# Gated attention block on one core: the first row maxima and shift rows moved into the projection part, the last batch's parts handled later

## Chip, core and metric

One core of a Trainium2 chip. The metric is the device time of one execution in microseconds (us); below it is given as the median of three runs. All times inside an execution are counted from its first instruction.

## What is computed

`x` has 8 batches of 512 positions and 128 channels. The reference is, cut short:

```python
xn = _layernorm(x, axis=-1)
s = _L0_attn_ref(xn, w_qkv, w_proj, b_proj)      # 16 heads of 8, RoPE on Q and K, causal, softmax, projection
g = _silu(_L0_ffn_ref(xn, w_gate, w_up, w_down))  # silu(xn @ wg.T) * (xn @ wu.T), then @ wd.T; weights int32 / 127
x = x + s * g
```

Everything is float32. Scores are `Q K^T / sqrt(8)` with -1e9 above the diagonal.

## The kernel before

The kernel writes out, for each of the five engines, its own stream of instructions, joined by semaphores. The order of work is the order of these streams; no scheduler stands between.

**Part one, batches 0 to 7.** For each batch b TensorE runs `transpose_in(b)` (L773), `down(b - 1)` (L781) and `products(b)`: three pairs of `gate` (L794) and `up` (L797) matmuls, two `qk` matmuls (L803, L805) and the v matmuls (L808). ScalarE makes the silu of each gate (L481), copies the transposed input (L470), stores v (L494) and the outer gate (L474). VectorE multiplies (`hidden`, L640) and turns Q and K: `ropc` (L652), `rops` (L654), their sum `roped` (L657). So that bfloat16 matmuls give float32 scores, the turned rows are split in three bfloat16 parts: `high_parts` (ScalarE, L486), `rest_of` (VectorE, L645), `mid_parts` (ScalarE, L490), `low_parts` (POOL, L370: `rest` minus the middle part). SyncE writes each batch's parts to a scratch in HBM with nine DMAs (`write_parts`, L287 and L289). TensorE's batches 2 to 7 and VectorE's are loops; POOL's and SyncE's are too.

**Part two, attention.** The 16 heads are four groups of four; a step (b, g) handles one group of one batch. `load_aug` (L301, four DMAs) brings a group's rows from the scratch into `QA` and `KA`. A row maximum is needed before the exponentials, as a shift. It is made two steps ahead, in five tiles: `max_tile` on TensorE (masks by L853, scores by L857, into one of two pairs of PSUM banks, `m_ps0` and `m_ps1`), `row_max` on VectorE (L730, L732 and L733, L735). POOL's `shift_parts` (L391 to L397) splits the maxima in three, TensorE transposes them (`transpose_shift`, L886), ScalarE copies them to `mT` (`copy_shift`, L532), and SyncE puts them into `QA` (L313, two DMAs). Then `exp_tile` (L834) makes the shifted scores, ScalarE the exponentials (L556), POOL masks the diagonals (L423), TensorE multiplies with V (`values`, L875).

Because the maxima run two steps ahead, the attention begins with two steps that have no exponentials, (-1,2) and (-1,3), which make the maxima of groups 0 and 1 of batch 0. Between them each engine does the last batch's leftovers (`tail`), and SyncE writes the last parts after (-1,3). SyncE's DMAs all stand in one queue: a load that stands behind a write is issued after it.

`m_ps0` is also banks 3 and 4, into which part one puts `up` 1 and `gate` 2; `m_ps1` (banks 5 and 6) holds `gate` 0, `up` 0 and then `qk`.

Of the kernel before, what the change touches and what calls it, by code (L numbers as in the profile page):

```python
# [27 lines left out]
PREPARED = 12  # L28
EPS = 1e-5
# [23 lines left out]
def attn_ffn_block(nc, x, w_qkv, w_proj, b_proj, w_gate, w_up, w_down,  # L53
# [13 lines left out]
    with ctx:  # L67
# [132 lines left out]
        def there(b, item):  # L200
            kind, g, k = item
            if kind == "exp":
                return exists(b, g)
            if kind == "shift":
                return exists(b, g + 1)
# [51 lines left out]
        def _(sp):  # L257
# [45 lines left out]

            def step(b, g):
                if not isinstance(b, int) or b >= 0:
                    load_aug(b, g + 3)
                if exists(b, g + 1):
                    gn = g + 1
                    wait_apart(sp, mt_copied, b * NG + gn + 1, wi_in, 48)
                    wait_apart(sp, e_done, b * (TILES * NG) + TILES * (gn - NG + 1), wi_in, 48)  # L310
                    for r in range(ROW_TILES):
                        first = HALF * r + SHIFT_ROW
                        sp.dma_start(QA[first:first + SHIFTS, gn % NG, :, :].rearrange("a h (i q) -> a (h i) q", q=P),  # L313
                                     mT[24 * r:24 * r + 24, gn % 2, :]).then_inc(shift_in[gn % 2], 16)
# [18 lines left out]
            with sp.Fori(1, B - 1) as b:  # L333
                write_parts(b)
            attention_steps(sp, step)
# [5 lines left out]
        def _(pool):  # L341
# [32 lines left out]
            low_parts(0)  # L374
            with pool.Fori(1, B - 1) as b:
                low_parts(b)

            def tail():
                low_parts(B - 1)

# [24 lines left out]
            def step(b, g):  # L405
                if g % 2 == 0 and exists(b, g):
# [32 lines left out]
            attention_steps(pool, step, tail)  # L439
# [3 lines left out]
        def _(act):  # L443
# [52 lines left out]

            def batch(b, first, final=False):
# [3 lines left out]
                gate(b, 0)  # L501
                if not first:
                    high_parts(b - 1)
# [19 lines left out]
            def tail():  # L523
                outer_gate(B - 1)
                high_parts(B - 1)

            def copy_shift(b, g):

                wait(act, mt_done, b * NG + g + 1)

                wait(act, shift_in[g % 2], b * 64 + 32 * ((g - 2) // 2 + 1))
                nc.scalar.activation(mT[:, g % 2, :], at("shift", (g - 1) % NG)[0:3 * GH * TB, 0:P // 2].bitcast(bf16),  # L532
                                     ACT.Copy).then_inc(mt_copied, 1)

# [6 lines left out]
            def step(b, g):  # L541
                for k in range(TILES):
# [14 lines left out]
                    if k == 2 and exists(b, g + 1):  # L557
                        copy_shift(b, g + 1)
# [4 lines left out]
                if isinstance(b, int) and b == -1 and g == 3:  # L563
# [6 lines left out]
            attention_steps(act, step, tail)  # L570
# [3 lines left out]
        def _(dve):  # L574
# [59 lines left out]

            def hidden(b, c):
# [12 lines left out]
            def rope(b):  # L648
# [5 lines left out]
                nc.vector.tensor_tensor(rops[:, ::-1, :], qk_at[:, :, :], sinT[:, :, :], ALU.mult).then_inc(turned, 1)  # L654
                wait(dve, turned, b * 2 + 2)
# [4 lines left out]
            def batch(b):  # L660
                hidden(b, 0)
# [3 lines left out]
                rope(b)  # L665

# [26 lines left out]
            batch(1)  # L693
            with dve.Fori(2, B) as b:
                batch(b)

            def tail():
                rest_of(B - 1)
# [22 lines left out]
            def row_max(b, g, t):  # L721
                n = b * (M_TILES * NG) + M_TILES * g + t
                wait(dve, m_done, n + 1)
                if t == 0:

                    wait(dve, msp_ready, b * NG + g - 1)
                top, src = rmax[:, g % 2, :, :, :], m_ps[(M_TILES * g + t) % 2]
                if t < 4:
                    if t < 2:
                        last = nc.vector.tensor_reduce(top[:, :, t, 3], src[:, :, :], AX.X, ALU.max)  # L730
                    else:
                        nc.vector.tensor_reduce(top[:, :, t - 2, 2], src[:, :, 0:384], AX.X, ALU.max)  # L732
                        last = nc.vector.tensor_reduce(top[:, :, t - 2, 0], src[:, :, 384:512], AX.X, ALU.max)  # L733
                else:
                    last = nc.vector.tensor_reduce(top[:, :, :, 1], src[:, :, :].rearrange("p r (h k) -> p r h k", h=2),  # L735
                                                   AX.X, ALU.max)
                last.then_inc(red_done, 1)

            def step(b, g):
                later = not isinstance(b, int)  # L740
                for t in range(M_TILES):
                    if exists(b, g + 2):
                        row_max(b, g + 2, t)
# [258 lines left out]
```

## Time and profile before

| | |
|---|---|
| median of 3 runs | 357.92 us (357.7 to 358.85) |
| the profiled execution | 357.83 us |
| its span, first to last instruction | 356.1 us |
| mean granted TensorE clock | 0.951 |
| TensorE matmuls busy | 319.6 us, 90% |
| VectorE busy | 277.6 us, 78% |
| ScalarE busy | 250.1 us, 70% |
| POOL busy | 155.8 us, 44% |
| chain that ended last | TensorE 61%, VectorE 10%, SyncE's DMA queue 5% |

The profile names engines PE (TensorE), PEld (its weight loads), DVE (VectorE), ACT (ScalarE), POOL and SP (SyncE); SPq is SyncE's DMA queue. A row of the timeline holds the start, the duration, the engine, the line, the operation with output and input, the number of instructions merged and, in brackets, the idle time before it with what ended it. Ends of matmuls are modelled, so where TensorE is packed the distance between starts tells more than a duration. A share of busy time is a mean over parts with different limits.

### The profile page before, as it was taken

What the parts mean: (1) busy time and instruction counts of PE and PEld (TensorE: products, weight loads), DVE (VectorE), ACT (ScalarE), POOL (GpSimd) and SP (SyncE); (2) the same over time, 40 slices, a digit from 0 to 9 for tenths busy, and PEclk for the clock granted to TensorE, in tenths of its full rate; (3) what the DMA queues carried; (4) which work ended last, traced back from release to release, by engine and by line L of the source; (5) the groups of instructions that cost most, each with busy time, mean ns of one, the idle gap of its engine ahead of it and who ended that gap; (6) DMA issues with size and microseconds to landing.
All of it is one profiled execution on the core that took longest, in us unless ns stands there. A gap on an engine that the chain in (4) does not pass through costs nothing.

```text
span 356.1 us, 11016 instructions
## 1 busy us (share of the span) xinstructions
PE 319.6 (90%) x3529; PEld 168.1 (47%) x3529; DVE 277.6 (78%) x396; ACT 250.1 (70%) x479; POOL 155.8 (44%) x326
## 2 busy tenths in 40 slices
PE   0699999999976669999999999999999999999882
PEld 0465566665652324444444545544543543544332
DVE  3797565675689739999999999999899899899112
ACT  1576664665632638898788888897887887888950
POOL 5000333203334414554484485385475465556550
PEclk9999999999995559999999999999999999999995
DMA  7900368665446721221231141132113113211002
GB/s 206 239 0 2 98 177 204 168 165 142 119 128 172 182 87 49 82 59 48 64 106 50 50 115 52 46 89 76 46 60 97 54 47 85 80 46 34 3 0 61
DMA packets 33951, 31.94 MB, mean 90 GB/s; under 512 B 5462, under 2 KB 27398, under 8 KB 33926
## 3 DMA queue, kind: packets, MB, share of 16 engines
q1 hardware_dynamic: 33174, 30.73, 32.0%
q10 hardware_dynamic: 752, 0.89, 0.9%
q8 instruction: 14, 0.23, 0.3%
q14 instruction: 11, 0.09, 0.1%
HBM read 16.53 MB, written 14.68 MB: 88 GB/s over the span
## 4 chain that ended last, share of the span: by engine, by line
PE 61%; DVE 10%; issue 9%; POOL 7%; SPq 5%; ACT 3%; DMA 3%; POOLq 1%; DVEq 1%
PE o_ps L875 14%; PE bank L834 9%; PE m_ps L857 7%; PE bank L781 5%; PE m_ps L853 4%; PE m_ps L794 3%; PE m_ps L797 3%; DVE rmax L730 3%; SPq L289 3%; POOL PT L423 3%; PE bank L910 2%; DMA PT<-in_w_down 2%; ACT PT L556 2%; PE bank L808 2%; PE m_ps L803 2%
## 5 line engine op out<-in xcount | busy, mean ns | idle before, releaser
L556 ACT ACTIVATE PT<-bank 128x512 f32<-128x512 f32 x320 | 169.9, 599 | 33.8 <-PE bank L834 32.1
L423 POOL TENSOR_SCALAR_AFFINE_SELECT PT<-PT 128x512 f32<-128x512 f32 x128 | 79.6, 637 | 87.3 <-ACT PT L556 87.3
L834 PE MATMUL bank<-QA,KA 51*128 51x384 bf16 (+3 forms) x512 | 101.7, 306 | 2.8 <-DMA QA<-mT 0.9
L875 PE MATMUL o_ps<-PT,Vb 128*32 128x512 f32 (+3 forms) x1024 | 89.3, 445 | 0.2 <-POOL PT L423 0.2
L857 PE MATMUL m_ps<-KA,QA 48*128 48x384 bf16 (+3 forms) x512 | 81.7, 311 | 0.0
L730 DVE TENSOR_REDUCE rmax<-m_ps 128x2 f32<-128x1024 f32 x64 | 75.5, 1220 | 6.4 <-PE m_ps L857 6.2
L853 PE MATMUL m_ps<-fall,pick 64*128 64x128 bf16 (+1 forms) x640 | 60.5, 214 | 9.2 <-DMA KA<-scratch 5.2
L732 DVE TENSOR_REDUCE rmax<-m_ps 128x2 f32<-128x768 f32 x64 | 61.1, 955 | 9.2 <-PE m_ps L857 7.8
L370 POOL TENSOR_TENSOR parts<-rest,parts 128x1024 f32 (+1 forms) x8 | 21.2, 2650 | 81.6 <-ACT parts L490 81.6
L834 PEld LDWEIGHTS bank<-QA,KA 51*128 51x128 bf16 x512 | 37.0, 95 | 41.3 <-ACT PT L556 13.7
L853 PEld LDWEIGHTS m_ps<-fall,pick 64*128 64x128 bf16 x640 | 31.0, 96 | 35.7 <-issue 17.3
L735 DVE TENSOR_REDUCE rmax<-m_ps 128x4 f32<-128x1024 f32 x32 | 39.0, 1219 | 1.2 <-PE m_ps L857 1.1
L857 PEld LDWEIGHTS m_ps<-KA,QA 48*128 48x128 bf16 x512 | 36.5, 98 | 0.0
L875 PEld LDWEIGHTS o_ps<-PT,Vb 128*32 128x32 f32 x1024 | 22.4, 108 | 26.4 <-issue 18.4
L640 DVE TENSOR_TENSOR PT<-m_ps,PT 128x512 f32<-128x512 f32 x16 | 11.1, 692 | 21.4 <-PE m_ps L797 16.5
L733 DVE TENSOR_REDUCE rmax<-m_ps 128x2 f32<-128x256 f32 x64 | 26.7, 416 | 0.0
L781 PE MATMUL bank<-wdT,PT 128*128 128x128 f32 x192 | 22.9, 276 | 0.1
L781 PEld LDWEIGHTS bank<-wdT,PT 128*128 128x128 f32 x192 | 22.1, 192 | 0.5 <-DVE PT L640 0.4
L532 ACT ACTIVATE mT<-bank 48x128 bf16<-48x128 bf16 x32 | 8.7, 272 | 16.0 <-PE bank L886 15.5
L794 PE MATMUL m_ps<-xnT,wgT 128*128 128x512 f32 x32 | 16.5, 598 | 1.0 <-ACT xnT L470 0.7
L717 DVE TENSOR_TENSOR rops<-bank,bias 128x512 f32<-128x512 f32 x8 | 5.5, 692 | 14.4 <-PE bank L910 14.4
L797 PE MATMUL m_ps<-xnT,wuT 128*128 128x512 f32 x32 | 16.3, 592 | 0.0
(88 smaller groups left out, 355.0 us busy)
## 6 DMA issues: line engine op xcount, KB each, us to landing
QA<-scratch SPq DMA_DIRECT2D x64, 96.0 KB, 2.4
KA<-scratch SPq DMA_DIRECT2D x64, 96.0 KB, 2.4
scratch<-parts SPq DMA_DIRECT2D x8, 384.0 KB, 3.8
scratch<-parts SPq DMA_DIRECT2D x16, 192.0 KB, 3.7
scratch<-parts SPq DMA_DIRECT2D x24, 128.0 KB, 2.6
x_all<-in_x SPq DMA_DIRECT2D x4, 512.0 KB, 9.0
scratch<-parts SPq DMA_DIRECT2D x8, 256.0 KB, 3.5
out_y<-rops SPq DMA_DIRECT2D x8, 256.0 KB, 2.4
```

Of the source, the lines that this page charges most:

```text
L423: nc.gpsimd.affine_select(out=blk, in_=blk, compare_op=ALU.is_ge, fill=0.0, base=0, pattern=[[0, GH], [1, P]], channel_multiplier=-1).then ...
L556: nc.scalar.activation(dst, src, ACT.Exp, scale=SCALE).then_inc(exp_done, 1)
L730: last = nc.vector.tensor_reduce(top[:, :, t, 3], src[:, :, :], AX.X, ALU.max)
L732: nc.vector.tensor_reduce(top[:, :, t - 2, 2], src[:, :, 0:384], AX.X, ALU.max)
L735: last = nc.vector.tensor_reduce(top[:, :, :, 1], src[:, :, :].rearrange("p r (h k) -> p r h k", h=2), AX.X, ALU.max)
L781: last = nc.tensor.matmul(bank[1][:, u * P:(u + 1) * P], hT[:, c, u * P:(u + 1) * P], wdT[:, c, :], start=(c == 0), stop=(c == HC - 1))
L794: nc.tensor.matmul(gate_at[c], wgT[:, c, :], xnT[:, :], start=True, stop=True).then_inc(gate_done, 1)
L797: nc.tensor.matmul(up_at[c], wuT[:, c, :], xnT[:, :], start=True, stop=True).then_inc(up_done, 1)
L834: last = nc.tensor.matmul(at("exp", g, k)[:, col:col + S - P * j], KA[at_row:at_row + rows, g, h // 2, P * j:P * (j + 1)], QA[at_row:at_ro ...
L853: nc.tensor.matmul(out, pick[rows, f, :], fall[rows, 0:out.shape[1], :], start=(f == 0), stop=False, skip_group_check=True)
L857: last = nc.tensor.matmul(dst[:, r, col:col + P * (i + 1)], QA[HALF * r:HALF * r + ROWS, slot, h, P * i:P * (i + 1)], KA[HALF * r:HALF * r ...
L875: last = nc.tensor.matmul(bank[O_BANK][32 * c:32 * c + 32, P * j:S], Vb[:, j, half, c, gl, :], PT[:, gg % 2, c, KEY_COL[j]:KEY_COL[j] + S ...
```

## The change

- The ten tiles of maxima of groups 0 and 1 of batch 0 are made inside part one. The table `EARLY` says which: tiles 0, 1, 2 in batch 3, 3 and 4 in batch 4, 5, 6, 7 in batch 5, 8 and 9 in batch 6. A batch has three places: after its second `qk` matmul (VectorE: between `rops` and `roped`), after its `down`, and after `up` 0 of the next batch. All go through `m_ps0`, so each waits for the reduction of the one before.
- In batch 7 the shift rows of group 0 are transposed into `m_ps0` after `up` 0, and TensorE waits for ScalarE's copy. POOL splits the maxima of groups 0 and 1 between `low_parts(5)` and `low_parts(6)`. SyncE puts the rows into `QA` ahead of `write_parts(6)`.
- The steps (-1,2) and (-1,3) are gone. The last batch's leftovers move into step (0,0): VectorE's `rest_of(7)`, ScalarE's `high_parts(7)` and `mid_parts(7)`; POOL's `low_parts(7)` and SyncE's nine writes of batch 7 move into step (0,1). SyncE's wait for all writes moves from step (0,0) to step (1,3).
- The loops over batches on TensorE and VectorE are written out.

```diff
+EARLY = {3: (0, 1, 2), 4: (3, 4), 5: (5, 6, 7), 6: (8, 9)}
...
-        def attention_steps(eng, step, tail=lambda: None):
-            step(-1, 2)
-            tail()
-            step(-1, 3)
+        def early(b, place):
+            return [divmod(n, M_TILES) for n in EARLY.get(b, ())[place:place + 1]]
...
+        def attention_steps(eng, step):
             for g in range(2 * NG):
                 step(g // NG, g % NG)
...
-                if isinstance(b, int) and b == 0 and g == 0:
+                if isinstance(b, int) and b == 1 and g == 3:
                     sp.wait_ge(parts_written, 144 * B)
-                if isinstance(b, int) and b == -1 and g == 3:
+                if isinstance(b, int) and b == 0 and g == 1:
                     write_parts(B - 1)
...
-            with sp.Fori(1, B - 1) as b:
+            with sp.Fori(1, B - 2) as b:
                 write_parts(b)
+            shift_rows(0, 0)
+            write_parts(B - 2)
             attention_steps(sp, step)
...
+                if isinstance(b, int) and b == 0 and g == 1:
+                    low_parts(B - 1)
...
+            low_parts(0)
+            with pool.Fori(1, B - 2) as b:
+                low_parts(b)
+            shift_parts(0, 0)
+            shift_parts(0, 1)
+            low_parts(B - 2)
+            attention_steps(pool, step)
...
                 gate(b, 0)
+                if final:
+                    copy_shift(0, 0, m_ps[0][:, 0, :])
                 if not first:
                     high_parts(b - 1)
...
+                    if k == 4 and isinstance(b, int) and b == 0 and g == 0:
+                        high_parts(B - 1)
...
                 nc.vector.tensor_tensor(rops[:, ::-1, :], qk_at[:, :, :], sinT[:, :, :], ALU.mult).then_inc(turned, 1)
+                for g, t in early(b, 0) if isinstance(b, int) else ():
+                    row_max(0, g, t, m_ps[0])
                 wait(dve, turned, b * 2 + 2)
...
             def batch(b):
+                for g, t in early(b - 1, 2):
+                    row_max(0, g, t, m_ps[0])
                 hidden(b, 0)
                 hidden(b, 1)
                 rest_of(b - 1)
                 hidden(b, 2)
                 rope(b)
+                for g, t in early(b, 1):
+                    row_max(0, g, t, m_ps[0])
...
                 last.then_inc(down_done, 1)
+                for g, t in early(b, 1):
+                    max_tile(0, g, t, m_ps[0])
...
                 for c in range(HC):
+                    if c == 1:
+                        for g, t in early(b - 1, 2):
+                            max_tile(0, g, t, m_ps[0])
+                        wait(pe, red_done, early_before(b))
+                        if b == B - 1:
+                            transpose_shift(0, 0, m_ps[0][:, 0, :])
+                            pe.wait_ge(mt_copied, 1)
...
+                for g, t in early(b, 0):
+                    wait(pe, h_ready, b * HC + 2)
+                    wait(pe, sg_stored, b * HC + 3)
+                    max_tile(0, g, t, m_ps[0])
                 wait(pe, sg_stored, b * HC + 2)
```

**TensorE, from `down` of one batch into the next batch's products.** Before, in the loop (L773 is the transpose of the input, L37 a register or a wait):

```order
L781 MATMUL bank<-wdT,PT 128x128 x11
L37 REGISTER_ALU [waits xnT_ready]
L794 MATMUL m_ps<-xnT,wgT 128x512 [waits turned]
L797 MATMUL m_ps<-xnT,wuT 128x512 [waits turned]
L794 MATMUL bank<-xnT,wgT 128x512 [waits v_stored]
```

Now, for `down` of batch 3 and the products of batch 4:

```order
L798 MATMUL bank<-wdT,PT 128x128 x11
L871 MATMUL m_ps<-fall,pick 128x64 [waits red_done]
L871 MATMUL m_ps<-fall,pick 128x64 x3
L875 MATMUL m_ps<-KA,QA 128x512 x2
L821 MATMUL m_ps<-xnT,wgT 128x512 [waits turned,xnT_ready]
L824 MATMUL m_ps<-xnT,wuT 128x512 [waits turned]
L871 MATMUL m_ps<-fall,pick 128x2x64 [waits red_done]
L871 MATMUL m_ps<-fall,pick 128x2x64 x3
L875 MATMUL m_ps<-KA,QA 128x384 x2
L875 MATMUL m_ps<-KA,QA 128x128 x2
L821 MATMUL bank<-xnT,wgT 128x512 [waits v_stored,red_done]
```

Two tiles of maxima have come in, and the second gate matmul (L821) has a wait for their reductions.

**VectorE, batch 3's turn and what follows it** (`ropc`, `rops`, `roped`, then the next batch's first product with the silu). Before:

```order
L652 TENSOR_TENSOR ropc<-m_ps,cosT 128x1024 [waits roped_ready,qk_done]
L654 TENSOR_TENSOR rops<-m_ps,sinT 128x2x512
L657 TENSOR_TENSOR roped<-ropc,rops 128x1024 [waits rest_ready,turned]
```

Now:

```order
L683 TENSOR_TENSOR ropc<-m_ps,cosT 128x1024 [waits roped_ready,qk_done]
L685 TENSOR_TENSOR rops<-m_ps,sinT 128x2x512
L657 TENSOR_REDUCE rmax<-m_ps 128x2 [waits m_done]
L690 TENSOR_TENSOR roped<-ropc,rops 128x1024 [waits rest_ready,turned]
L657 TENSOR_REDUCE rmax<-m_ps 128x2 [waits m_done]
L659 TENSOR_REDUCE rmax<-m_ps 128x2 [waits m_done]
L660 TENSOR_REDUCE rmax<-m_ps 128x2
L671 TENSOR_TENSOR PT<-m_ps,PT 128x512 [waits down_done,up_done,sg_stored]
```

One reduction now stands ahead of `roped`, and two more tiles' reductions ahead of the next batch's first product.

**SyncE's queue after its loop of writes.** Before, the loop ends with batch 6, and this follows (L313 shift rows, L287 and L289 the nine writes of batch 7, L301 the load of group 3):

```order
L313 DMA QA<-mT 3x8x128 [waits wi_in,mt_copied]
L313 DMA QA<-mT 3x8x128
L287 DMA scratch<-parts 64x6x512 [waits wi_in,lo_ready,parts_written]
L289 DMA scratch<-parts 64x3x512 x2
L287 DMA scratch<-parts 64x4x512
L289 DMA scratch<-parts 64x2x512 x2
L287 DMA scratch<-parts 64x2x512
L289 DMA scratch<-parts 64x512 x2
L301 DMA QA<-scratch 48x1024 [waits wi_in]
```

Now the loop ends with batch 5, the rows above stand there with batch 6's writes, and batch 7's stand here, after the copies of step (0,1) and before the load that step (0,3) uses:

```order
L309 DMA KA<-scratch 48x1024
L317 DMA QA<-mT 3x8x128 [waits wi_in,mt_copied]
L317 DMA QA<-mT 3x8x128
L295 DMA scratch<-parts 64x6x512 [waits wi_in,lo_ready,parts_written]
L297 DMA scratch<-parts 64x3x512 x2
L295 DMA scratch<-parts 64x4x512
L297 DMA scratch<-parts 64x2x512 x2
L295 DMA scratch<-parts 64x2x512
L297 DMA scratch<-parts 64x512 x2
L309 DMA QA<-scratch 48x1024 [waits e_done,wi_in]
```

The nine writes of the last batch have moved behind the loads of group 3 and of the next batch's group 0.

## Rows read from the trace of the kernel before

**Rows 1.** Timeline: gate 0 of batches 4, 5, 6; second qk and v of batch 6.

```profile
59.21 1.02 PE L794 MATMUL m_ps<-xnT,wgT 128*128 128x512 f32 x2
...
70.46 1.02 PE L794 MATMUL m_ps<-xnT,wgT 128*128 128x512 f32 x2
...
81.34 1.02 PE L794 MATMUL m_ps<-xnT,wgT 128*128 128x512 f32 x2
...
87.35 1.02 PE L805 MATMUL m_ps<-xnT,wqk 128*128 128x512 f32 x2
88.21 1.05 PE L808 MATMUL bank<-wqkv,xnT 128*128 128x128 f32 x8
```

**Rows 2.** Timeline of batch 6: VectorE's turn and POOL's `low_parts`.

```profile
88.41 1.23 DVE L652 TENSOR_TENSOR ropc<-m_ps,cosT 128x1024 f32<-128x1024 f32 x1 [0.94 <-PE m_ps L805]
...
89.55 1.22 DVE L654 TENSOR_TENSOR rops<-m_ps,sinT 128x1024 f32<-128x1024 f32 x1
...
90.80 1.22 DVE L657 TENSOR_TENSOR roped<-ropc,rops 128x1024 f32<-128x1024 f32 x1
...
91.28 2.73 POOL L370 TENSOR_TENSOR parts<-rest,parts 128x1024 f32 x1 [8.14 <-ACT parts L490]
```

**Rows 3.** Timeline: the first tiles of maxima and their reductions.

```profile
102.75 0.23 PE L853 MATMUL m_ps<-fall,pick 64*128 64x64 bf16 x4
...
103.04 0.22 PE L853 MATMUL m_ps<-fall,pick 64*128 64x64 bf16 x4
...
103.25 2.36 DVE L730 TENSOR_REDUCE rmax<-m_ps 128x2 f32<-128x1024 f32 x2 [0.34 <-PE m_ps L857]
...
105.52 0.95 DVE L732 TENSOR_REDUCE rmax<-m_ps 128x2 f32<-128x768 f32 x1
...
106.85 0.39 PE L853 MATMUL m_ps<-fall,pick 64*128 64x128 bf16 x4 [0.58 <-DVE rmax L733]
```

**Rows 4.** Timeline: POOL and VectorE at the same time, batch 4 and later.

```profile
69.15 2.14 POOL L370 TENSOR_TENSOR parts<-rest,parts 128x1024 f32 x1 [8.14 <-ACT parts L490]
...
69.85 2.52 DVE L657 TENSOR_TENSOR roped<-ropc,rops 128x1024 f32<-128x1024 f32 x1
...
109.04 1.22 DVE L645 TENSOR_TENSOR rest<-roped,parts 128x1024 f32<-128x1024 f32 x1
...
109.29 1.02 POOL L391 CAST msp<-rmax 128x16 bf16<-128x16 f32 x1 [4.40 <-DVE rmax L735]
```

**Rows 5.** Timeline: a transpose of shift rows and its copy.

```profile
111.43 0.29 PE L886 MATMUL bank<-idh,msp 128*32 128x128 bf16 x2 [1.54 <-POOL msp L397]
...
111.77 0.27 ACT L532 ACTIVATE mT<-bank 48x128 bf16<-48x128 bf16 x1 [7.23 <-PE bank L886]
```

**Rows 6.** Timeline: SyncE's queue, and the start of step (0,1).

```profile
105.19 0.65 SPq L287 DMA_DIRECT2D scratch<-parts  x1
...
113.56 1.71 SPq L313 DMA_DIRECT2D QA<-mT  x2
...
123.18 0.59 SPq L301 DMA_DIRECT2D QA<-scratch  x1
...
127.47 0.29 PE L853 MATMUL m_ps<-fall,pick 64*128 64x64 bf16 x4 [5.20 <-DMA KA<-scratch]
```

**Rows 7.** Timeline: shift copies of step (0,1); starts of steps (0,2) and (0,3).

```profile
132.13 1.48 SPq L313 DMA_DIRECT2D QA<-mT  x2
...
136.43 0.23 PE L853 MATMUL m_ps<-fall,pick 64*128 64x64 bf16 x4
...
142.91 0.23 PE L853 MATMUL m_ps<-fall,pick 64*128 64x64 bf16 x4
```

**Rows 8.** Windows of 1 us: busy time (instructions) per engine, granted clock, DMA share, GB/s.

```profile
105.00:106.00 1.00, 0.38 (x10) 0.23 (x8) 1.00 (x2) 0.00 (x0) 0.00 (x0) 0.96 0.00 0
106.00:107.00 1.00, 0.41 (x8) 0.15 (x6) 1.00 (x3) 0.00 (x0) 0.00 (x0) 0.50 0.44 103
...
133.00:134.00 1.00, 1.00 (x15) 0.61 (x15) 1.00 (x2) 0.99 (x2) 0.64 (x1) 0.88 0.03 6
```

More of the change, by code:

```diff
@@ L204, in there @@
             if kind == "shift":
-                return exists(b, g + 1)
+                return not (isinstance(b, int) and b < 0) and exists(b, g + 1)
             if kind == "sums" and g == 3:
@@ L521, in _ @@
             batch(B - 1, False, True)
[L523 to L533, printed above, removed]
+            outer_gate(B - 1)
             def copy_o(b, half):
@@ L568, in step @@
                     copy_o(b, 0)
-            attention_steps(act, step, tail)
+            attention_steps(act, step)
         @block.vector
@@ L633, in _, with row_max @@
                                         1.0, None, ALU.mult).then_inc(wT_ready, 1)
+            def row_max(b, g, t, src=None):
+                n = b * (M_TILES * NG) + M_TILES * g + t
+                wait(dve, m_done, n + 1)
+                if t == 0:
+                    wait(dve, msp_ready, b * NG + g - 1)
+                top, src = rmax[:, g % 2, :, :, :], src or m_ps[(M_TILES * g + t) % 2]
+                if t < 4:
+                    if t < 2:
+                        last = nc.vector.tensor_reduce(top[:, :, t, 3], src[:, :, :], AX.X, ALU.max)
+                    else:
+                        nc.vector.tensor_reduce(top[:, :, t - 2, 2], src[:, :, 0:384], AX.X, ALU.max)
+                        last = nc.vector.tensor_reduce(top[:, :, t - 2, 0], src[:, :, 384:512], AX.X, ALU.max)
+                else:
+                    last = nc.vector.tensor_reduce(top[:, :, :, 1], src[:, :, :].rearrange("p r (h k) -> p r h k", h=2),
+                                                   AX.X, ALU.max)
+                last.then_inc(red_done, 1)
             def hidden(b, c):
@@ L692, in _ @@
             invert(2, B, 2)
-            batch(1)
-            with dve.Fori(2, B) as b:
+            for b in range(1, B):
                 batch(b)
-            def tail():
-                rest_of(B - 1)
             def normalise(b, half):
@@ L743, in step @@
                         row_max(b, g + 2, t)
+                    if t == 2 and not later and b == 0 and g == 0:
+                        rest_of(B - 1)
                     if t == 2 and g == 1 and (later or b >= 1):
@@ L749, in step @@
                         projected(b - 1)
-            attention_steps(dve, step, tail)
+            attention_steps(dve, step)
             wait(dve, s_ready, B)
@@ L810, in products @@
                 last.then_inc(v_done, 1)
-            transpose_in(0)
-            products(0)
-            transpose_in(1)
-            down(0)
-            products(1)
-            with pe.Fori(2, B) as b:
-                transpose_in(b)
-                down(b - 1)
-                products(b)
-            down(B - 1)
             def exp_tile(b, g, k):
@@ L843, in max_tile @@
                 n = b * (M_TILES * NG) + M_TILES * g + t
-                wait(pe, red_done, n - 1)
+                wait(pe, red_done, n - 1 if dst is None else n)
                 slot = g % NG
@@ L878, in values, with transpose_shift @@
                 last.then_inc(pv_done, 1)
-            def transpose_shift(b, g):
-                if not exists(b, g):
-                    return
+            def transpose_shift(b, g, dst):
                 wait(pe, msp_ready, b * NG + g + 1)
-                wait_free(pe, b, "shift", g - 1)
                 for c in range(2):
-                    last = nc.tensor.transpose(at("shift", g - 1)[32 * c:32 * c + 32, 0:P // 2].bitcast(bf16),
+                    last = nc.tensor.transpose(dst[32 * c:32 * c + 32, 0:P // 2].bitcast(bf16),
                                                msp[:, 32 * c:32 * c + 32], idh[:, :])
@@ L916, in step @@
                 exp_tile(b, g, 0)
+                if isinstance(b, int) and b == 0 and g == 0:
+                    pe.wait_ge(g_stored, B)
                 exp_tile(b, g, 1)
@@ L921, in step @@
                 values(b, g - 1, 0)
-                transpose_shift(b, g + 1)
+                if exists(b, g + 1):
+                    wait_free(pe, b, "shift", g)
+                    transpose_shift(b, g + 1, at("shift", g))
                 exp_tile(b, g, 3)
@@ L947, in step @@
                     project(b)
+            transpose_in(0)
+            products(0)
+            transpose_in(1)
+            down(0)
+            products(1)
+            pe.wait_ge(pool_prep, PREPARED)
+            pe.wait_ge(mask_ready, 2)
+            for b in range(2, B):
+                transpose_in(b)
+                down(b - 1)
+                products(b)
+            down(B - 1)
             pe.wait_ge(turned, 2 * B)
```

61 lines of the change are left out of this document (21 added, 40 removed).

## Prediction

> **What bounds the kernel now.** I read the windows of 1 us first (where is the clock down?), then TensorE's timeline, then what it waited for, then SyncE's queue back from that wait. Until 102.75 us the kernel is in its first part (batches 0 to 7), and TensorE has no gap: gate 0 of batch 5, then of batch 6, starts at 70.46 and 81.34, so a batch costs 10.9 us of packed matmuls [rows 1]. Whatever is put on TensorE there, and whatever TensorE is made to wait there, lengthens the program one for one, unless it comes back later.
>
> From 102.75 on the bound is another. The eighth batch's `down` is done and the first row maxima begin [rows 3]. Step (0,1) of the attention, the first that needs the fourth group's rows, begins only at 127.47, after 5.20 us of waiting for `KA<-scratch` [rows 6]. That load stood in SyncE's one queue behind the nine writes of batch 6 (first at 105.19), the two shift copies of group 0 (113.56) and the nine writes of batch 7; its four issues begin at 123.18 [rows 6]. This is the place that the change aims at: the stretch from 102.75 to 127.47 is 24.7 us, set at its end by the queue and not by maxima. From step (0,2) on TensorE is packed again: (0,2) begins at 136.43, (0,3) at 142.91 [rows 7].
>
> **The ten tiles on TensorE.** A tile of maxima takes the place between two tile starts, 102.75 and 103.04, 0.28 us at the full clock [rows 3]; those with 128-column diagonals stream 768 columns for 640 and come to 0.32. Ten make 3.0 us, all on the path in part one.
>
> **The third tile of batches 3 and 5.** It shares the one pair of banks with `up` 1 and `gate` 2, and `gate` 1 of the next batch waits for its reductions. From tile to reduction 0.50 us pass (102.75 to 103.25), and from the 768-wide reduction to the next tile that waits for the pair 1.33 (105.52 to 106.85) [rows 3]. TensorE has 0.32 of this 1.83 as work, so it stands for 1.5 us, twice: 3.0.
>
> **The second tile (batches 3 to 6), and POOL.** This term rests on order. Count from the start of the second `qk` matmul (87.35). VectorE's `ropc` follows at +1.06, `rops` 1.14 later, then today `roped` [rows 2]. Now a reduction of 1.13 stands between, and `roped` would start at +4.47. POOL's subtraction `low_parts` starts 3.07 after the v matmuls (88.21 to 91.28) [rows 1, 2]; these move by one tile only, so it starts at +0.86+0.28+3.07 = +4.21. Today VectorE starts first by 0.48; after the change POOL would by 0.26. What that does stands in one batch of this trace: POOL started at 69.15 and took 2.14, `roped` started at 69.85 and took 2.52 instead of 1.22, ending 3.22 after POOL's start [rows 4, 2]. The other way round, POOL's small cast, begun 0.25 after VectorE's `rest`, took 1.02 and ended with it [rows 4]. The later of the two waits for the earlier.
>
> The Trainium skill ("SBUF — State Buffer", section "Who interferes with whom") has it that a VectorE instruction with two SBUF inputs and a GpSimd one that reads SBUF exclude each other whole, and that issue order decides who blocks; by that rule the exchange of order here costs VectorE its full turn, and had the two merely shared bandwidth the term would be far smaller. The trace agrees with the rule in both directions, 2.52 us against 1.22 and the cast's 1.02.
>
> So `roped` ends at +4.21+3.22 = +7.4, and the second tile's reduction reports at about +8.65. TensorE wants that report at +7.15: 0.86 for `qk` itself, 4.0 for v, transposes and `down` (from 88.21 to the next batch's gate 0, 81.34+10.88), 0.56 for two tiles, 1.72 for gate 0 and up 0, which are two of the 0.86 spacings. It waits 1.5 us, in four batches: 5.9. Without the exchange the report would come at +6.9 and cost nothing. These are the two ends, 0 and 5.9; I take 5.9, because the start times differ by 0.26 and the spacings repeat to a few hundredths.
>
> **The shift rows in batch 7.** After the last reduction POOL's four small operations are mostly done, if its `low_parts` ran first. Transposing and copying take 0.34 to the copy's start and 0.27 for it [rows 5], and TensorE waits for the copy: with two hand-overs 0.9. If `low_parts` starts late instead (no exchange), POOL ends 1.3 after TensorE asks: then 2.2. Against all this, one batch now runs 11.25 (59.21 to 70.46) instead of 10.88 [rows 1]; that 0.4 lies under the new waits and goes.
>
> **Delay D of part one:** 3.0+3.0+5.9+0.9-0.4 = 12.4 us. Unrolled loops on TensorE and VectorE I count at nothing: the loop's batches show no gap on TensorE, and VectorE's branches lie in its idle time. If code loading broke into TensorE it would add, and no row bounds that well; the unrolled attention steps after 136 show none.
>
> **What comes back.** Batch 6's parts still wait for v of batch 7, so they move with D: first write at 105.19+D. Nine writes take until 113.56+D, and now the load of group 3 is next. From its first issue to the step took 4.29 us (123.18 to 127.47) [rows 6]. Step (0,1) begins at 117.85+D instead of 127.47: 9.6 - D. Step (0,0) ends long before: between `down` and step (0,1) lie 15.1 us, and a step at the lower clock took 8.96 (127.47 to 136.43), to which the copies of batch 7's parts, each about a microsecond, are added on ScalarE and VectorE. So the whole removal of two early steps shows only through the queue.
>
> **What is lost again.** Batch 7's nine writes now stand behind the shift copies of step (0,1), issued 4.66 after its start (132.13) and 1.5 long [rows 7], and ahead of the load that step (0,3) wants. Writes 7.6 us (8.4 for batch 6, 7.8 for batch 7, the gaps within), load 4.3: the rows land 18.1 after the start of step (0,1). Step (0,3) began 15.4 after it. It waits 2.7, and TensorE, packed behind it, never gives it back.
>
> **Sum:** D - 9.6 + 2.7 = +5.5 us. The profiled execution is 357.83 us (span 356.1), level with the median of 357.92, so the forecast is 357.9+5.5 = **363.4 us**. About 0.3%, 1.1 us, is what can be told from no change.
>
> **Rivals.**
> *The clock falls inside part one.* The granted clock was 1.00 until about 105.9 and 0.50 from there (0.96, then 0.50), after three us of tiles that waited for reductions (TensorE busy 0.38 of the last one); it came back in the window 133 to 134, after five us of unbroken work [rows 8]. The waits above leave, in batches 4 and 6, three us with one tile of work in them. Price: step (0,1) at the lower clock (1.2 GHz) took 8.96, step (0,2) at 2.4 GHz 6.48 [rows 6, 7], so about 2.5 per fall: 365.9 with one, 368.4 with two. Against it: the gaps are isolated.
> *No exchange.* If POOL starts a third of a us later than I reckon, VectorE keeps its place: D is 3.0+3.0+2.2-0.4 = 7.8, and the sum +0.9: 358.8.
> *Faster: the queue's gain is kept.* If in addition batch 7's writes are through when step (0,3) wants its rows (they must be 2.7 us quicker, or the step that much later), the end comes 9.6-7.8 = 1.8 sooner: 356.1. It decides for faster wherever D stays under 9.6 with that wait gone. For it: the waiting load at 127.47 is real; against: nine writes took 8.4 and 7.8 us here.
> That the tiles and shift rows do not move is excluded by the order of instructions.
>
> **Chances.** Forecast 0.38, clock falls 0.24, no exchange 0.20, queue's gain kept 0.12, something unlisted 0.06, spread over all signs. No exchange lies at the edge of no change: a bit over half of it counts as same, the rest as slower. Together faster 0.13, same 0.15, slower 0.72. The range reaches from most of the faster case to two falls of the clock: 356.9 to 368.4; the forecast's own range is 361 to 365.
>
> **What would show it.** `roped` of batches 3 to 6 near 2.5 us, with POOL's subtraction at 2.1; TensorE waiting for reductions ahead of gate 1 in batches 4 to 7, by 1.5 to 3 us; `down` of batch 7 ending near 115; step (0,1) near 130, still after a wait for `KA<-scratch`; step (0,3) after another of 2 to 3 us; from there steps as long as today. I am wrong if `roped` stays at 1.2 us, if the last `down` ends before 111, if the first attention steps run without a wait for a load, or if the clock is below 1.00 ahead of 105 us.

## Result and profile after

The changed kernel takes 362.99 us (median of 4 runs, 361.18 to 363.99), the kernel before 358.19 us in the same comparison: ratio 1.0127, 95% interval 1.0077 to 1.0177. It is slower by 4.8 us; 363.4 was forecast. The profiled execution was the slowest of the four, 363.99 us with a span of 362.3 us, 6.2 more than the span before, and what follows is read from it. The total came out, and several of the terms behind it did not, so that the hit is in part luck.

Timeline of the changed kernel around the end of batch 3 (L832 is the second `qk`, L839 v, L690 `roped`, L381 `low_parts`, L871 and L875 a tile, L821 a gate, L824 an up):

```profile
54.96 1.02 PE L832 MATMUL m_ps<-xnT,wqk 128*128 128x512 f32 x2
...
55.91 0.23 PE L871 MATMUL m_ps<-fall,pick 64*128 64x64 bf16 x4
...
56.29 1.16 PE L839 MATMUL bank<-wqkv,xnT 128*128 128x128 f32 x8
...
59.42 1.22 DVE L690 TENSOR_TENSOR roped<-ropc,rops 128x1024 f32<-128x1024 f32 x1
59.48 3.15 POOL L381 TENSOR_TENSOR parts<-rest,parts 128x1024 f32 x1 [8.73 <-ACT parts L502]
...
62.80 0.29 PE L871 MATMUL m_ps<-fall,pick 64*128 64x128 bf16 x4
...
64.69 1.12 PE L821 MATMUL bank<-xnT,wgT 128*128 128x512 f32 x2 [1.39 <-DVE rmax L660]
```

`roped` still starts first, by 0.06 us, so it takes 1.22, as it does in all eight batches, and POOL pays: its 3.15 are the 1.16 until VectorE's instruction has ended and 2.0 of its own. The third tile's wait is there, 1.39 us, and again in batch 6. The second tile makes nobody wait. But a tile takes more room on TensorE than was reckoned; here is the second of batch 4, from the last rows of `down` to gate 1:

```profile
71.91 2.84 PE L798 MATMUL bank<-wdT,PT 128*128 128x128 f32 x24
...
74.68 0.29 PE L871 MATMUL m_ps<-fall,pick 64*128 64x128 bf16 x4
...
75.12 1.12 PE L821 MATMUL m_ps<-xnT,wgT 128*128 128x512 f32 x2
...
76.08 1.02 PE L824 MATMUL m_ps<-xnT,wuT 128*128 128x512 f32 x2
...
76.94 1.02 PE L821 MATMUL bank<-xnT,wgT 128*128 128x512 f32 x2
```

From the tile's start to gate 0 it is 0.44 us, not 0.32; gate 0 keeps TensorE for 0.96 instead of the 0.86 between the next two starts; and the tile itself starts 0.1 late behind float32 work (2.77 us from the start of `down`, against 2.68 before, 56.53 to 59.21). The sum is about 0.6 us a tile.

The shift rows in batch 7, then SyncE's queue and the steps (L901 the transpose, L514 the copy, L295 a write, L309 a load, L317 a shift copy):

```profile
104.44 0.23 PE L901 MATMUL m_ps<-idh,msp 128*32 128x128 bf16 x2 [1.06 <-POOL msp L401]
104.71 0.27 ACT L514 ACTIVATE mT<-m_ps 48x128 bf16<-48x128 bf16 x1 [1.56 <-PE m_ps L901]
...
105.03 1.13 PE L821 MATMUL bank<-xnT,wgT 128*128 128x512 f32 x2 [0.36 <-ACT mT L514]
...
113.95 0.23 PE L871 MATMUL m_ps<-fall,pick 64*128 64x64 bf16 x4
...
116.19 0.73 SPq L295 DMA_DIRECT2D scratch<-parts  x1
...
123.49 0.59 SPq L309 DMA_DIRECT2D QA<-scratch  x1
...
127.69 0.29 PE L871 MATMUL m_ps<-fall,pick 64*128 64x64 bf16 x4 [6.48 <-DMA KA<-scratch]
...
134.07 0.71 SPq L295 DMA_DIRECT2D scratch<-parts  x1
...
141.39 0.54 SPq L309 DMA_DIRECT2D QA<-scratch  x1
...
146.03 0.29 PE L871 MATMUL m_ps<-fall,pick 64*128 64x64 bf16 x4 [3.12 <-DMA KA<-scratch]
...
155.62 0.23 PE L871 MATMUL m_ps<-fall,pick 64*128 64x64 bf16 x4
```

The last row is the start of step (1,0). In the kernel before it was this one:

```profile
149.54 0.23 PE L853 MATMUL m_ps<-fall,pick 64*128 64x64 bf16 x4
```

Part one ends at 113.95 instead of 102.75 [rows 3]. Step (0,1) starts at 127.69, 0.2 us later than before [rows 6], after a wait for the same load. Step (0,3) starts at 146.03 instead of 142.91 [rows 7]: the nine writes from 134.07 to 141.4 stand ahead of its load. There 3.1 us are lost, and behind them 3 more, which the windows show (columns as in rows 8):

```profile
118.00:119.00 1.00, 1.00 (x14) 0.43 (x9) 1.00 (x2) 1.00 (x3) 0.64 (x1) 0.57 0.95 213
...
131.00:132.00 1.00, 1.00 (x12) 0.14 (x6) 0.00 (x1) 0.00 (x0) 0.00 (x0) 0.60 0.08 16
...
140.00:144.00 4.00, 2.90 (x46) 1.29 (x41) 2.98 (x5) 3.16 (x7) 1.82 (x5) 1.00 0.58 166
144.00:148.00 4.00, 1.68 (x15) 0.62 (x15) 1.22 (x1) 0.34 (x1) 1.07 (x4) 0.68 0.40 121
148.00:152.00 4.00, 4.00 (x26) 1.42 (x24) 1.48 (x3) 2.31 (x6) 0.16 (x1) 0.50 0.12 39
152.00:156.00 4.00, 4.00 (x62) 2.12 (x60) 3.96 (x7) 3.05 (x6) 1.36 (x3) 0.97 0.02 6
```

In the wait the granted clock falls to 0.50, 1.2 GHz. Step (0,3) then takes 9.59 us (146.03 to 155.62) where it took 6.63 (142.91 to 149.54). In part one the clock stays at 1.00 through both gaps of 1.39. The fall that the kernel before has at the start of its attention, at 105.9 us [rows 8], has not gone: here it comes at 118.1, and the clock is back at 131.8, inside step (0,1), as before.

### The profile page after: what moved, and what is told of

Read it like the earlier page. It is cut to its first block, busy times and chain, and to the rows that moved or that the text cites. A ratio compares the mean times of both kernels' runs of the same rounds, so it can differ in the third digit from the quotient of the medians.

```text
span 362.3 us, 10911 instructions
## 1 busy us (share of the span) xinstructions
PE 323.0 (89%) x3529; PEld 167.1 (46%) x3529; DVE 276.4 (76%) x396; ACT 249.7 (69%) x479; POOL 157.3 (43%) x326
## 4 chain that ended last, share of the span: by engine, by line
PE 60%; issue 12%; DVE 8%; POOL 7%; SPq 6%; ACT 3%; DMA 2%; POOLq 1%; DVEq 0%; ACTq 0%
PE o_ps L893 13%; PE bank L852 8%; PE m_ps L875 7%; PE bank L798 4%; PE m_ps L871 4%; PE m_ps L821 4%; PE m_ps L824 4%; DVE rmax L657 3%; POOL PT L429 3%; SPq L297 3%; PE bank L925 2%; PE bank L821 2%; PE bank L839 2%; ACT PT L567 2%; PE m_ps L832 2%
## 5 line engine op out<-in xcount | busy, mean ns | idle before, releaser
L657 DVE TENSOR_REDUCE rmax<-m_ps 128x2 f32<-128x1024 f32 x64 | 75.8, 1221 | 11.0 <-PE m_ps L875 10.6
L875 PE MATMUL m_ps<-KA,QA 48*128 48x384 bf16 (+3 forms) x512 | 79.7, 302 | 0.0
L871 PE MATMUL m_ps<-fall,pick 64*128 64x128 bf16 (+1 forms) x640 | 59.4, 211 | 9.6 <-DMA KA<-scratch 9.6
L381 POOL TENSOR_TENSOR parts<-rest,parts 128x1024 f32 (+1 forms) x8 | 23.7, 2968 | 85.6 <-ACT parts L502 85.6
L852 PEld LDWEIGHTS bank<-QA,KA 51*128 51x128 bf16 x512 | 36.2, 94 | 44.6 <-ACT PT L567 15.7
L871 PEld LDWEIGHTS m_ps<-fall,pick 64*128 64x128 bf16 x640 | 30.3, 95 | 37.4 <-issue 22.4
L875 PEld LDWEIGHTS m_ps<-KA,QA 48*128 48x128 bf16 x512 | 35.3, 95 | 0.0
L506 ACT ACTIVATE v_all<-bank 128x512 f32<-128x512 f32 (+1 forms) x8 | 4.8, 597 | 20.1 <-PE bank L839 20.1
L821 PE MATMUL m_ps<-xnT,wgT 128*128 128x512 f32 x32 | 17.8, 640 | 0.7 <-ACT xnT L482 0.7
L824 PE MATMUL m_ps<-xnT,wuT 128*128 128x512 f32 x32 | 17.5, 630 | 0.0
```

Of the source, the lines that this page charges most:

```text
L821: nc.tensor.matmul(gate_at[c], wgT[:, c, :], xnT[:, :], start=True, stop=True).then_inc(gate_done, 1)
L824: nc.tensor.matmul(up_at[c], wuT[:, c, :], xnT[:, :], start=True, stop=True).then_inc(up_done, 1)
L852: last = nc.tensor.matmul(at("exp", g, k)[:, col:col + S - P * j], KA[at_row:at_row + rows, g, h // 2, P * j:P * (j + 1)], QA[at_row:at_ro ...
L871: nc.tensor.matmul(out, pick[rows, f, :], fall[rows, 0:out.shape[1], :], start=(f == 0), stop=False, skip_group_check=True)
L875: last = nc.tensor.matmul(dst[:, r, col:col + P * (i + 1)], QA[HALF * r:HALF * r + ROWS, slot, h, P * i:P * (i + 1)], KA[HALF * r:HALF * r ...
```

## Experiments

Each experiment was timed beside the kernel before on the same chip; ratios are to it. e1 to e4, e5 to e10, and e11 ran on three different chips, and the changed kernel itself in a comparison of its own, so between these groups the ratios are compared and not the times. "Part one" is counted below from the second `qk` of batch 3, which leaves out differences in the start-up.

**e1, the written-out loops alone.** Edit to the kernel before:

```diff
-            with dve.Fori(2, B) as b:
+            for b in range(2, B):
                 batch(b)
...
-            with pe.Fori(2, B) as b:
+            for b in range(2, B):
                 transpose_in(b)
```

> The kernel before, with the batch loops of TensorE and VectorE written out and nothing else. The changed kernel's second qk matmul of batch 3 starts at 54.96 us, before any tile was added, and at 54.34 before: 0.6 us. Theory A (written-out loops cost this 0.6 once, the tiles the rest): 358.2 + 0.6 = 358.8 us, and batches of 10.9 us. Theory B (the written-out code costs something in each batch, and the tiles themselves only the 0.3 of the prediction): some 3 us more, 361 us, with batches of 11.3 us and more.

Measured: 358.88 us, ratio 1.0001 (0.9966 to 1.0035). From the second `qk` of batch 3 to the end of part one it is 48.7 us (56.21 to 104.94), and 48.4 before (54.34 to 102.75): theory A for the batches. The written-out loops cost nothing that can be told. The 0.6 us at batch 3 is no cost of theirs either: that `qk` started between 53.7 and 56.2 us in the kernels run here, as the start-up went.

**e2, ten small bfloat16 matmuls.** The kernel of e1, with `tiny()` at the ten places of the tiles:

```diff
+            def tiny():
+                for r in range(ROW_TILES):
+                    rows = slice(HALF * r, HALF * (r + 1))
+                    nc.tensor.matmul(m_ps[0][:, r, 0:HALF], pick[rows, 0, :], fall[rows, 0:1, :], start=True,
+                                     stop=True, skip_group_check=True)
```

> As the run with written-out loops, with a pair of bfloat16 matmuls of 64 columns (about 0.03 us of columns at the full clock) at each of the ten places where the changed kernel has a tile; nothing waits for them or reads them. Theory A (each stay of bfloat16 matmuls between float32 ones costs TensorE 0.3 us of changing over): +3 us in part one, which the write queue hands on whole: about 361.8 us, and each place about 0.3 us in the starts around it. Theory B (a change costs nothing beyond the columns): within 0.5 us of the run with written-out loops.

Measured: 360.44 us, ratio 1.0044 (1.0017 to 1.007). TensorE's timeline after batch 3 (L778 is `tiny`, L803 a gate, L806 an up; the last row is the end of part one):

```profile
55.56 1.02 PE L814 MATMUL m_ps<-xnT,wqk 128*128 128x512 f32 x2
56.51 0.20 PE L778 MATMUL m_ps<-fall,pick 64*128 64x64 bf16 x2
56.64 1.16 PE L821 MATMUL bank<-wqkv,xnT 128*128 128x128 f32 x8
...
60.98 1.13 PE L803 MATMUL m_ps<-xnT,wgT 128*128 128x512 f32 x2
61.95 1.02 PE L806 MATMUL m_ps<-xnT,wuT 128*128 128x512 f32 x2
62.90 0.20 PE L778 MATMUL m_ps<-fall,pick 64*128 64x64 bf16 x2
63.03 1.13 PE L803 MATMUL bank<-xnT,wgT 128*128 128x512 f32 x2
...
106.91 0.23 PE L868 MATMUL m_ps<-fall,pick 64*128 64x64 bf16 x4
```

Gate 0 to gate 1 takes 2.05 us and not 1.72: 0.33 for two matmuls of 64 columns that nobody waits for. From the `qk` of batch 3 to the end of part one it is 51.35 us, 2.9 more than before and 2.6 more than e1, so 0.26 to 0.29 for each of the ten. Theory A's price holds in the trace. What makes it is not shown: the pairs differ from their neighbours in number format (bfloat16 for float32) and also in shape (64 rows of the array for 128), and no run has one without the other. The time moved by 1.6 to 1.9 us rather than 3; the return of the clock in step (0,1) differs between the traces by as much (10.9 us for that step in the profile of e1, 9.2 in e2's), so the time alone would not settle it.

**e3, the last writes three a step.** Edit to the changed kernel (the second argument picks from `PAIRS`; the semaphore waits stay with the first three):

```diff
-                if isinstance(b, int) and b == 0 and g == 1:
-                    write_parts(B - 1)
+                if isinstance(b, int) and b == 0 and g >= 1:
+                    write_parts(B - 1, (g - 1,))
```

> The changed kernel with the nine writes of batch 7 split: three each behind the shift copies of steps (0,1), (0,2) and (0,3). Theory A (the nine writes ahead of the load make step (0,3) wait 3.1 us, and that wait lets the clock fall for another 3.0): step (0,3) starts without a wait, at about 142.8, the clock stays at 1.00 behind 133, and the time is 6 us less, 357 us. Theory B (the load is late anyway, because three writes take 2.5 us in each step, or the clock falls for another reason): a wait of 1 to 3 us is left, and with it the clock's fall: 360 to 363 us.

Measured: 357.97 us, ratio to before 0.9982 (0.9953 to 1.001), 5 us under the changed kernel. The starts of steps (0,1), (0,2), (0,3):

```profile
126.46 0.29 PE L875 MATMUL m_ps<-fall,pick 64*128 64x64 bf16 x4 [6.10 <-DMA KA<-scratch]
...
135.51 0.23 PE L875 MATMUL m_ps<-fall,pick 64*128 64x64 bf16 x4
...
142.06 0.23 PE L875 MATMUL m_ps<-fall,pick 64*128 64x64 bf16 x4
```

Step (0,3) waits for nothing, and the clock stays at 1.00 in the windows from 140 to 152. Theory A: the loss of the change sits at this one place, half wait and half clock, and what is left of the change cannot be told from nothing (its interval takes in 1). The expected 6 us came out as 5.

**e4, POOL ahead of `roped`.** In the changed kernel the first tile of a batch moves behind the v matmuls:

```diff
-                for g, t in early(b, 0):
-                    wait(pe, h_ready, b * HC + 2)
-                    wait(pe, sg_stored, b * HC + 3)
-                    max_tile(0, g, t, m_ps[0])
                 wait(pe, sg_stored, b * HC + 2)
...
                 last.then_inc(v_done, 1)
+                for g, t in early(b, 0):
+                    wait(pe, h_ready, b * HC + 2)
+                    wait(pe, sg_stored, b * HC + 3)
+                    max_tile(0, g, t, m_ps[0])
```

> The changed kernel with the first tile of each batch behind the v matmuls instead of ahead of them. VectorE's order stays; POOL's low_parts comes 0.45 us earlier and so ahead of roped in batches 3 to 6. Theory A (the later of the two waits for the earlier's end, as the prediction assumed, and only the order was mispredicted): roped takes about 2.5 us in four batches, POOL's subtraction 2.1 there, TensorE waits some 0.7 us more in each, and the time is 2 to 3 us more: 365.5 us. Theory B (that one 2.52 us roped had another cause): roped stays at 1.22, and the time at 363 us.

Measured: 363.1 us, ratio to before 1.0127 (1.0071 to 1.0183), level with the changed kernel. The mechanism is there, with a small price:

```profile
72.97 2.61 DVE L690 TENSOR_TENSOR roped<-ropc,rops 128x1024 f32<-128x1024 f32 x1
...
76.77 1.12 PE L821 MATMUL bank<-xnT,wgT 128*128 128x512 f32 x2 [0.36 <-DVE rmax L662]
```

`roped` takes 2.61 to 2.68 us in batches 3 to 6, and POOL's subtraction 2.13. Gate 0 to gate 1 grows by 0.52 to 0.54 us in batches 4, 5 and 6, and shrinks by 0.62 in batch 7, because POOL, having gone first, splits the maxima sooner. Part one, from the `qk` of batch 3, is 0.9 us longer (59.9 against 59.0). The expected 2 to 3 us did not come: theory A on the cause, neither on the size.

**e5, gate 1 ahead of the waits.** In the changed kernel the waits stand where the banks are first written:

```diff
-                        wait(pe, red_done, early_before(b))
                         if b == B - 1:
+                            wait(pe, red_done, early_before(b))
                             transpose_shift(0, 0, m_ps[0][:, 0, :])
-                            pe.wait_ge(mt_copied, 1)
...
                                      stop=True).then_inc(gate_done, 1)
+                    if c == 1:
+                        wait(pe, red_done, early_before(b))
+                        if b == B - 1:
+                            pe.wait_ge(mt_copied, 1)
                     wait(pe, *free_up[c])
```

> The changed kernel with TensorE's waits for the reductions (batches 4 to 7) and for the shift rows' copy (batch 7) moved from ahead of gate 1 to ahead of up 1, the first matmul that writes into the pair of banks. Theory A (the waits of 1.4, 1.4 and 1.1 us read in the changed trace stand on the path, and one 0.86 us matmul fits into each): part one 2.5 us shorter, step (0,1) at 2.5 us earlier, 360.5 us. Theory B (VectorE or ScalarE is what part one follows by now, TensorE only waits elsewhere): less than 0.5 us, 363 us.

Measured: 361.0 us, ratio to before 1.0077 (1.0031 to 1.0123). Here the first row is the second `qk` of batch 3, the second `up` 1 behind the third tile, the last the end of part one:

```profile
54.09 1.02 PE L835 MATMUL m_ps<-xnT,wqk 128*128 128x512 f32 x2
...
63.82 1.12 PE L827 MATMUL m_ps<-xnT,wuT 128*128 128x512 f32 x2 [0.33 <-DVE rmax L660]
...
110.94 0.23 PE L874 MATMUL m_ps<-fall,pick 64*128 64x64 bf16 x4
```

Part one from the `qk` of batch 3 is 56.85 us, 2.1 less, and the wait for the third tile's reduction 0.33 instead of 1.39. By the trace the waits of TensorE were on the path; theory A, a little smaller than expected. The time alone does not show it, as this interval overlaps with that of the changed kernel (1.0077 to 1.0177); e10 against e9 does.

**e8, the kernel before with its last writes spread.** No early tile; only this:

```diff
-                if isinstance(b, int) and b == 0 and g == 0:
+                if isinstance(b, int) and b == 1 and g == 3:
                     sp.wait_ge(parts_written, 144 * B)
-                if isinstance(b, int) and b == -1 and g == 3:
-                    write_parts(B - 1)
+                if isinstance(b, int) and b == 0 and g < 3:
+                    write_parts(B - 1, (g,))
```

> The kernel before, with nothing changed but the nine writes of batch 7: three each behind the loads and shift copies of steps (0,0), (0,1) and (0,2), and the wait for all writes in step (1,3). None of the early tiles. Theory A (SyncE's queue alone set the start of step (0,1) at 127.47): the load of group 3 is issued 7.8 us earlier, step (0,1) starts when (0,0) is through, near 123.5, and the time is 4 us less, 354 us. Theory B (the early tiles were needed, since the maxima steps at VectorE's pace set it as well, or the spread writes make later loads late): 357 to 358 us.

Measured: 350.64 us, ratio 0.982 (0.9771 to 0.9869). The end of part one, then the start of step (0,1):

```profile
102.35 0.23 PE L857 MATMUL m_ps<-fall,pick 64*128 64x64 bf16 x4
...
121.42 0.29 PE L857 MATMUL m_ps<-fall,pick 64*128 64x64 bf16 x4
```

19.1 us between them, where it was 24.7, with no wait for a load. Theory A, and 3 us better than expected. Some 2 of these are that step (0,1) starts at 121.4 and not near 123.5: in the trace of before TensorE's wait of 5.20 had begun at 122.27 already, so step (0,0) was read as ending too late. The rest has no cause shown. The wait for all writes moved together with the writes, so the 7 us belong to both.

**e9, both batches' writes spread behind the early tiles.** The changed kernel without its `write_parts(B - 2)` after `shift_rows(0, 0)`, and in `step`:

```diff
-                if isinstance(b, int) and b == 0 and g == 1:
-                    write_parts(B - 1)
+                if isinstance(b, int) and 4 * b + g < 6:
+                    write_parts(B - 2 + (4 * b + g) // 3, ((4 * b + g) % 3,))
```

> The changed kernel with the writes of batches 6 and 7 both spread, three DMAs behind the load and shift copies of each of the steps (0,0) to (1,1), so that no load stands behind nine writes. Theory A (part one's extra 10 to 11 us is worth its price once the queue does not set the end of step (0,0)): step (0,1) starts when (0,0) is through, 8.5 us behind down of batch 7, near 122.5, step (0,3) does not wait, and the time is about 11 us less than the changed kernel's, 352 us, less than the 354 us expected of the kernel before with its writes spread. Theory B (the shift copies of step (0,1) and the loads behind three writes each are late by 1 to 3 us per step): 355 to 358 us.

Measured: 352.34 us, ratio 0.9852 (0.9815 to 0.9888).

```profile
113.26 0.23 PE L874 MATMUL m_ps<-fall,pick 64*128 64x64 bf16 x4
...
121.72 0.29 PE L874 MATMUL m_ps<-fall,pick 64*128 64x64 bf16 x4 [0.89 <-DVE rmax L663]
```

From the end of part one to step (0,1) it is 8.5 us here and 19.1 in e8. The early tiles take 10.6 us off the start of the attention, and part one is 10.6 us longer for them (59.0 against 48.4). Step (0,1) starts at 121.7 in one and 121.4 in the other. The time is the expected 352 us, but e8 was not to be as fast, and it is: with the queue out of the way the early tiles earn nothing. The ranges of the two overlap (e8 350.35 to 352.77, e9 352.04 to 352.51), so that they cost something is not shown.

**e10, both: writes spread and gate 1 ahead of the waits** (the edits of e5 and e9).

> The run with both batches' writes spread, and TensorE's waits behind gate 1 as well. If both terms stand on the path and add: another 2.5 us, 349.5 us. If the queue or VectorE takes over as the bound of step (0,0): as the run with the writes spread alone.

Measured: 348.91 us, ratio 0.9742 (0.9702 to 0.9783), the best here: 9 us under the kernel before. The end of part one and the start of step (0,1):

```profile
110.94 0.23 PE L877 MATMUL m_ps<-fall,pick 64*128 64x64 bf16 x4
...
119.09 0.29 PE L877 MATMUL m_ps<-fall,pick 64*128 64x64 bf16 x4 [1.11 <-DVE rmax L663]
```

The terms add: step (0,1) starts 2.6 us earlier than in e9, and the median is 3.4 lower. It is also 1.7 below that of e8, whose range of runs (350.35 to 352.77) does not meet its own (347.62 to 349.57). Only with TensorE's waits filled do the early tiles earn something.

**e11, two tiles a batch.** The kernel of e10 with

```diff
-EARLY = {3: (0, 1, 2), 4: (3, 4), 5: (5, 6, 7), 6: (8, 9)}
+EARLY = {3: (0, 1), 4: (2, 3), 5: (4, 5), 6: (6, 7), 7: (8, 9)}
...
             shift_parts(0, 0)
-            shift_parts(0, 1)
             low_parts(B - 2)
+            shift_parts(0, 1)
...
             pe.wait_ge(h_ready, HC * B)
+            pe.wait_ge(red_done, 10)
             attention_steps(pe, step)
```

> The run with the writes spread and the waits behind gate 1, with two tiles in each of batches 3 to 7 (none in the third place), the last tile behind down of batch 7, POOL's split of group 1 behind low_parts(6), and TensorE waiting for the last reduction ahead of the attention. Theory A (a third tile in a batch costs 0.6 us of its own and half a microsecond of wait that gate 1 leaves over; the last tile now stands off the path of v): part one up to v of batch 7 shorter by 1.5 us, but some 1.5 us of wait for the last reduction at the start of the attention: 347.5 to 349 us. Theory B (step (0,0) is set by ScalarE's exponentials and the last wait lies on the path whole): 350 us.

Measured: 350.92 us, ratio 0.9793 (0.9747 to 0.9839). The median is 2 us above that of e10, on another chip, and the intervals of the two ratios overlap, so the traces have to tell. The `qk` of batch 7 comes 2.05 us earlier (104.37 against 106.42), but in that batch, as in batch 4, POOL does start ahead of `roped`:

```profile
108.57 2.12 POOL L384 TENSOR_TENSOR parts<-rest,parts 128x1024 bf16<-128x1024 f32 x1 [8.91 <-ACT parts L505]
108.89 2.88 DVE L693 TENSOR_TENSOR roped<-ropc,rops 128x1024 f32<-128x1024 f32 x1
...
113.28 0.23 PE L877 MATMUL m_ps<-fall,pick 64*128 64x64 bf16 x4 [3.24 <-DVE rmax L665]
```

The last reduction waits behind it, and the attention starts with a wait of 3.24 us. From the `qk` of batch 7 to step (0,1) it is 16.0 us (104.37 to 120.40) where e10 has 12.7 (106.42 to 119.09): the wait lies on the path whole, as in theory B, and step (0,1) starts 1.3 us later than in e10. Of the 3.24 us, 1.66 are `roped`'s (2.88 for 1.22), made by the very exchange that was expected of the change; without it 1.6 would be left by estimate, near the 1.5 of theory A. The clock holds through the whole wait and falls two us behind it:

```profile
112.00:113.00 1.00, 0.00 (x0) 0.00 (x0) 0.91 (x1) 0.00 (x0) 0.00 (x0) 1.00 0.00 0
...
115.00:116.00 1.00, 0.90 (x11) 0.69 (x12) 1.00 (x1) 1.00 (x4) 0.00 (x0) 0.62 0.00 0
```

## Why the prediction was right and where it was not

The direction and the size held: 363.4 forecast, 362.99 measured. So did the two waits for a load that it named, ahead of step (0,1) and of step (0,3). One step failed, the exchange of POOL and `roped`, and others were mis-sized the other way. Point by point:

- *Ten tiles, 3.0 us.* Too small by half. Part one from the `qk` of batch 3 grew by 10.6 us (48.4 to 59.0). Take off 2.8 for the third tiles' waits and 1.9 for batch 7, and add the 0.4 that went: 6.3 us remain for ten tiles, 0.63 each. The 0.28 of rows 3 lies between two bfloat16 tiles; e2 shows that a visit from float32 work costs 0.3 on top.
- *Third tile, 1.5 us twice.* Measured 1.39 twice. Right.
- *Second tile, 5.9 us.* The step that failed. Reckoned was that POOL starts 0.26 ahead of `roped`; it started 0.06 behind. `roped` stood where it was reckoned (4.46 us behind the `qk` at 54.96, against 4.47); POOL came 0.31 late (4.52 against 4.21), because of three delays of 0.1 us that I had left out: the tile starts 0.95 behind the `qk` and not 0.86, v 0.38 behind the tile and not 0.28, and v's eight matmuls take 1.16 and not 1.05. The term was 0, and `roped` at 1.2 us was one of the prediction's own signs of being wrong. TensorE waited ahead of gate 1 in batches 4, 6 and 7, not in 5. Even with the exchange made (e4) it is some 0.5 a batch and not 1.5, since the longer tiles also make TensorE ask later: 7.97 us behind the `qk` there (68.44 to 76.41), and not 7.15.
- *Shift rows, 0.9.* Measured 1.9, near the 2.2 that was given for the case without exchange.
- *D, 12.4.* The last `down` ended 11.2 us later, of which 0.6 is start-up. 10.6 is what the terms above give: 3.3 too little for the tiles and 1.0 for the shift rows, 5.9 too much for the second tile and 0.2 for the third. That they nearly cancel is luck.
- *What comes back, 9.6.* From the first of batch 6's writes to step (0,1) it took 11.5 us (116.19 to 127.69), not 12.7; with the smaller D step (0,1) is 0.2 later instead of 2.8.
- *Step (0,3), 2.7.* Measured 3.12, and shown by e3. The nine writes took 7.3 (134.07 to 141.39) where 7.6 was reckoned; 7.8 was named for them, but in the trace of before they took 7.3 as well (115.88 to 123.18).
- *The clock.* Named as a rival inside part one, where gaps of this size left it at 1.00. It fell in the wait ahead of step (0,3) instead and cost 3.0 us in the profiled execution. The price (2.5 by the rows) was fair, the place wrong, and the forecast had left it out.
- *The total.* 0.2 at step (0,1), 2.9 more at step (0,3) and 3.0 of clock make 6.1 of the 6.2 us between the two spans. The forecast's 5.5 were 2.8 at step (0,1) and 2.7 at step (0,3). So the 2.6 too many at step (0,1) made up for the 3.0 of the clock that were missing: again luck. The median grew by 4.8 and not 6.2; which of the terms is smaller in the other executions is not shown.

On the second tile the Trainium skill's rule ("SBUF — State Buffer", section "Who interferes with whom") was weighed: the later of two such instructions is blocked until the earlier has ended. The runs agree each time, `roped` takes 2.61 us behind POOL in e4 and 2.88 in e11, POOL 3.15 behind `roped` in the changed kernel. The rule was not what failed, only the reckoning of who is first.

The large edit moved the time so little because its two halves cancel. The two steps that it takes away cost 10.6 us, and TensorE, which had no gap in part one, pays 10.6 us for the same tiles there (e8 against e9). What was really to be had, 7 us (e8), lay in the order of SyncE's queue, and this change only moved batch 7's nine writes from ahead of one load to ahead of another.

## What to carry to other kernels

When an engine waits for a load, look first at what stands ahead of the load in its queue: spreading nine writes that nobody was waiting for, and moving the wait for them, brought 7 us without any of the rest. Work put on an engine without gaps is paid in full, plus what its neighbours lose by it (here 0.3 us for each visit of bfloat16 matmuls among float32 ones) and every wait that comes with it, so put a wait where the bank is first written and fill it with a matmul. Where two instructions exclude each other and start within a few tenths, reckon both orders and take the range over them, as three terms of 0.1 us turned the order round here.

## What the hardware showed

- TensorE, packed with float32 matmuls, loses 0.26 to 0.29 us by a pair of bfloat16 matmuls of 64 columns on 64 rows (e2, mean of ten). In the rows of e2 it is 0.09 ahead of the pair, 0.13 from its start to the next instruction, and 0.1 behind it, where the next float32 instruction occupies 0.96 us for 0.86. Whether the format or the shape does it is open.
- The granted clock stayed at 1.00 through waits of 1.39 us in part one, fell to 0.50 in a wait of 3.12 (changed kernel), and stayed at 1.00 through one of 3.24, to fall two us behind it (e11).
- It came back at 131.8 us in the changed kernel, 4.1 us into step (0,1), and 6.1 us into step (0,3); in e1 only 10.4 us into step (0,1), with TensorE busy nearly throughout:

```profile
130.00:136.00 6.00, 5.87 (x44) 2.23 (x42) 3.58 (x4) 3.51 (x7) 0.64 (x1) 0.50 0.23 68
136.00:142.00 6.00, 6.00 (x65) 2.49 (x63) 3.96 (x6) 3.48 (x8) 2.59 (x7) 0.68 0.21 62
```

- Step (0,1) took 8.6 us in the trace of the changed kernel and 10.9 in e1's, with the same work on TensorE. One execution of each kernel was traced, so how much of the spread of 2 to 4 us between runs this makes is not shown.
